# A recommendation tower on one core: TensorE's passes as one loop body, ids broadcast by DMA, Gram quarters back to back

**Profile.** One profiled execution on the slowest core, in us unless ns is written; L12 is line 12 of the kernel. 1 busy time (PEld: TensorE's weight loads), 2 busy tenths in 40 slices (PEclk: granted clock), 3 DMA queues, 4 the chain that ended last, 5 costly groups with the idle time before them and its releaser, 6 DMA issues.

```text
span 414.4 us, 14826 instructions
## 1 busy us (share of the span) xinstructions
PE 372.1 (90%) x6552; PEld 336.3 (81%) x6552; DVE 243.4 (59%) x273; ACT 152.6 (37%) x337; POOL 250.7 (60%) x266
## 2 busy tenths in 40 slices
PE   0688577999999999999999999999999999999685
PEld 0687466988898899988899898988898889989575
DVE  6698764684279724784179725794179725781212
ACT  3454432352333532342323532352333532352321
POOL 6777777777775477727775477737776477720000
PEclk9979979999999999999999999999999999999989
DMA  7996122212221122102221122112221022110000
GB/s 203 259 296 223 47 53 55 59 47 61 54 54 47 27 61 56 51 22 59 55 54 47 27 55 56 51 28 54 54 55 51 22 61 54 51 27 3 3 3 1
DMA packets 13904, 26.37 MB, mean 64 GB/s; under 512 B 6957, under 2 KB 7725, under 8 KB 13711
## 3 DMA queue, kind: packets, MB, share of 16 engines
q0 software_dynamic: 8192, 16.79, 15.5%
q1 hardware_dynamic: 5636, 8.62, 7.7%
q10 hardware_dynamic: 20, 0.08, 0.1%
HBM read 25.47 MB, written 0.01 MB: 61 GB/s over the span
## 4 chain that ended last, share of the span: by engine, by line
PE 85%; issue 5%; DMA 3%; ACT 3%; DVE 2%; SPq 1%; ACTq 0%
PE oh_ps L598 39%; PE work_ps L627 13%; PE work_ps L690 8%; PE tr_ps L609 7%; PE work_ps L701 6%; PE work_ps L683 3%; PE work_ps L642 3%; DMA emb<-table 3%; PE ids_ps L579 3%; ACT emb_t L320 2%; DVE onehot L454 2%; SPq L227 1%; PE work_ps L668 1%; PE work_ps L660 1%; PE work_ps L664 1%
## 5 line engine op out<-in xcount | busy, mean ns | idle before, releaser
L273 POOL DMA_INDIRECT emb<-table,ids_sb x256 | 249.7, 975 | 114.6 <-issue 82.6
L454 DVE TENSOR_TENSOR onehot<-ids_ps,row_f 125x1024 fp32r<-125x1024 f32 (+1 forms) x160 | 189.1, 1243 | 69.1 <-PE ids_ps L579 69.1
L598 PE MATMUL oh_ps<-onehot,hi 125*128 125x256 f32 x656 | 173.9, 301 | 13.0 <-DVE lo L467 5.9
L598 PE MATMUL oh_ps<-onehot,lo 125*128 125x256 f32 x656 | 165.2, 287 | 0.3 <-issue 0.3
L598 PEld LDWEIGHTS oh_ps<-onehot,hi 125*128 125x128 f32 x656 | 127.9, 195 | 24.8 <-issue 16.1
L598 PEld LDWEIGHTS oh_ps<-onehot,lo 125*128 125x128 f32 x656 | 128.5, 196 | 0.5 <-issue 0.5
L304 ACT ACTIVATE emb_t<-oh_ps 128x256 f32<-128x256 f32 x80 | 49.5, 638 | 110.8 <-PE oh_ps L598 110.8
L627 PE MATMUL work_ps<-emb_t 128*32 128x26 f32 x4096 | 54.6, 195 | 8.4 <-issue 4.0
L627 PEld LDWEIGHTS work_ps<-emb_t 128*32 128x32 f32 x4096 | 45.4, 110 | 18.4 <-issue 11.1
L325 ACT ACTIVATE gram<-work_ps 128x416 f32<-128x416 f32 x32 | 16.6, 518 | 97.4 <-PE work_ps L627 97.4
L494 DVE SCALAR_TENSOR_TENSOR top_in<-work_ps,top_in 128x512 fp32r<-128x512 f32 x16 | 11.1, 691 | 65.9 <-ACT top_in L347 65.7
(11 more groups left out here) (56 smaller groups left out, 209.8 us busy)
## 6 DMA issues: line engine op xcount, KB each, us to landing
emb<-table,ids_sb POOLq DMA_INDIRECT x256, 2.5
emb_t<-table SPq DMA_DIRECT2D x6, 448.0 KB
dense_sb<-dense_t SPq DMA_DIRECT2D x1, 1024.0 KB, 20.6
emb<-table SPq DMA_DIRECT2D x2, 448.0 KB
gram<-w SPq DMA_DIRECT2D x1, 768.0 KB, 5.1
pairs<-table SPq DMA_DIRECT2D x1, 560.0 KB
pairs<-w SPq DMA_DIRECT2D x1, 512.0 KB, 3.9
gram<-table SPq DMA_DIRECT2D x1, 448.0 KB
```

Source lines behind the costliest of these rows:

```text
L273: pool.indirect_dma_start(emb[:, i, s, :], None, tables[t], bass.IndirectOffsetOnAxis(ap=ids_sb[:, i, t:t + 1], axis=0),).then_inc(gathere ...
L454: dve.tensor_tensor(onehot[:, n % ONEHOT_BUFFERS, 0:h, :], ids_ps[0:CHUNK_ROWS, u % 2, :].unsqueeze(1).to_broadcast([CHUNK_ROWS, h, PAIR]) ...
L598: mm = pe.matmul(oh_ps[u % 2][:, 0, :], part[:, CHUNK_BASE[u] + chunk, :], onehot[:, (HALVES * u + s) % ONEHOT_BUFFERS, c, :], start=chunk ...
```

**Timings so far.**

| what | value |
|---|---|
| time, median of 3 runs | 415.15 us (414.54 to 416.17) |
| profiled execution, its own time / span | 416.24 / 414.4 us |
| granted TensorE clock, mean | 0.979 |
| TensorE busy | 372.1 us, 90% of the span |
| VectorE / ScalarE / GpSimd busy | 243.4 / 152.6 / 250.7 us |
| instructions executed | 14826 |
| HBM read | 25.47 MB |

**Task.**

```python
e = jnp.stack([tbl_0[ids[:, 0]], ..., tbl_25[ids[:, 25]]], axis=1)        # 2048 x 26 x 128
combined = jnp.concatenate([r_dense_output[:, None, :], e], axis=1)       # 2048 x 27 x 128
interactions = jnp.einsum('bfd,bgd->bfg', combined, combined)
iu, ju = jnp.triu_indices(27, k=1)
z = jnp.concatenate([r_dense_output, interactions[:, iu, ju]], axis=1)
h = jnp.concatenate([z, r_dense_output], axis=1)
h = jnp.maximum(h @ W_top1 + b_top1, 0.0)     # 607 x 512
h = jnp.maximum(h @ W_top2 + b_top2, 0.0)     # 512 x 256
y = h @ W_top3                                # 256 x 1
```

**Patch.** TensorE's eight passes become one loop (`Fori(0, STEPS)`) whose body holds work of passes b, b-1 and b-2 under guards (`If`). The semaphores that the first pass would have no predecessor for are raised at the start by `AHEAD`. The other engines' first pass stays apart and their later passes are one loop, with guards on VectorE. `spread` is gone: SyncE broadcasts the ids of two tables to 128 partitions by DMA, into SBUF, five DMAs a pass; the row numbers move from SBUF to PSUM. The dense input is loaded by pass. The four Gram quarters stand back to back at the end of a pass, in banks 2, 0, 2, 1. Transposes, turns and the layers move to other places in the pass; the odd turns are moved by VectorE.

```diff
-IN_EMB_T = 6
+AHEAD = 2
+IN_EMB_T = 7
-H2_BANK, GRAM_BANK = 0, 2
+H2_BANK = 0
+GRAM_BANK = [[2, 0], [2, 1]]
 # SyncE
+            def spread_ids(b, k):
+                sp.dma_start(ids_b[:, 2 * k:2 * k + 2, :], ids_t[bass.ds(b, 1), 2 * k:2 * k + 2, :].to_broadcast([P, 2, PAIR]))\
+                  .then_inc(ids_b_ready[k], 16)
 # GpSimd, in the loop
-                    pool.wait_ge(transposed, b * (2 * NG) + ((i + 1) * NG - 2 * NG))
                     for g in range(NG):
+                        if g % 2 == 0:
+                            pool.wait_ge(transposed, b * (2 * NG) + (i * NG + g + 2 - 2 * NG))
                         gather(i, g)
 # VectorE
-                    ids_ps[0:CHUNK_ROWS, u % 2, :].unsqueeze(1).to_broadcast([CHUNK_ROWS, h, PAIR]),
+                    ids_b[0:CHUNK_ROWS, u, :].unsqueeze(1).to_broadcast([CHUNK_ROWS, h, PAIR]),
...
+            with dve.Fori(1, STEPS) as b:
+                make_table(b, 2)
+                make_table(b, 3)
+                take_turn(b - 1, 1)
+                make_table(b, 4)
+                take_turn(b - 1, 3)
+                make_table(b, 5)
+                with dve.If(b > 1):
+                    last_layer(b - 2)
+                make_table(b, 6)
+                make_table(b, 7)
+                for f in range(2):
+                    pairs_lo(b - 1, f)
+                make_table(b, 8)
+                make_table(b, 9)
+                relu_lo(b - 1, 0)
+                with dve.If(b < LAST):
+                    make_table(b + 1, 0)
+                relu_lo(b - 1, 1)
+                dense_lo(b)
+                with dve.If(b < LAST):
+                    make_table(b + 1, 1)
 # TensorE
-            def spread(b, u):
-                for k in range(2):
-                    mm = pe.matmul(ids_ps[:, k, :], pick[:, u + k:u + k + 1].to_broadcast([ONE, P]),
-                                   ids_f[:, bass.ds(b * PAIR, PAIR)], start=True, stop=True)
-                mm.then_inc(ids_spread, 1)
...
-            for b in range(1, STEPS):
-                step(b, b == LAST)
+            with pe.Fori(0, STEPS) as b:
+                unit(b, 0)
+                transposes(b, 0, 0)
+                transposes(b, 0, 1)
+                unit(b, 1)
+                transposes(b, 0, 2)
+                transposes(b, 0, 3)
+                unit(b, 2)
+                with pe.If(b > 0):
+                    turn(b - 1, 0)
+                    turn(b - 1, 1)
+                unit(b, 3)
+                with pe.If(b > 0):
+                    turn(b - 1, 2)
+                    turn(b - 1, 3)
+                unit(b, 4)
+                with pe.If(b > 1):
+                    pe.wait_ge(pairs_act, b * len(TURNS_ACT) + AHEAD)
+                    second(b - 2)
+                unit(b, 5)
+                with pe.If(b > 0):
+                    turn_pairs(b - 1)
+                unit(b, 6)
+                unit(b, 7)
+                transposes(b, 1, 0)
+                transposes(b, 1, 1)
+                unit(b, 8)
+                transposes(b, 1, 2)
+                transposes(b, 1, 3)
+                with pe.If(b > 0):
+                    first(b - 1, 0)
+                unit(b, 9)
+                with pe.If(b > 0):
+                    first(b - 1, 1)
+                for i in range(2):
+                    for u in range(2):
+                        gram_products(b, i, u)
+            for n in range(NT):
+                turn(LAST, n)
+            pe.wait_ge(pairs_act, STEPS * len(TURNS_ACT) + AHEAD)
+            second(LAST - 1)
+            turn_pairs(LAST)
+            for f in range(2):
+                first(LAST, f)
             second(LAST)
```

More of the change, by code:

```diff
@@ L68 @@
 H1_BANK = [0, 1]
-H2_BANK, GRAM_BANK = 0, 2
+H2_BANK = 0
+GRAM_BANK = [[2, 0], [2, 1]]
 SPLIT_PRODUCTS = [(0, 0), (1, 0), (0, 1)]
-IN_EMB_T = 6
-IN_EMB, IN_GRAM, IN_PAIRS = IN_EMB_T + 2, IN_EMB_T + 3, IN_EMB_T + 4
-LAST_TURNS_DVE = (1, 3)
+AHEAD = 2
+IN_EMB_T = 7
+TURNS_ACT, TURNS_DVE = [n for n in range(NT) if n % 2 == 0], [n for n in range(NT) if n % 2]
 def pair_base(m):
@@ L108, in build @@
         onehot = sb("onehot", [CHUNK_ROWS, ONEHOT_BUFFERS, max(HALF), PAIR], f32r)
[L109 to L110 removed]
+        ids_b = sb("ids_b", [P, ONE, PAIR], i32)
         row_i = {c: sb(f"row_i{c}", [P, c], i32) for c in sorted(set(CHUNKS))}
[L112 removed]
         ident = sb("ident", [P, P])
@@ L126, in build @@
         y_pair = sb("y_pair", [P, 2])
-        y_sb = sb("y_sb", [P, TILES])
-        dense_in = [top_in[:, 0, a, :] for a in range(2)]
+        y_sb = sb("y_sb", [P, 2 * AHEAD + TILES])
         pairs_in = [top_in[:, 1:4, a, :] for a in range(2)]
@@ L158, in build @@
         table_ready = [sem(f"table_ready{u}") for u in range(ONE)]
-        ids_t_ready = sem("ids_t_ready")
+        ids_b_ready = [sem(f"ids_b_ready{k}") for k in range(ONE // 2)]
         dense_ready = sem("dense_ready")
         w1_ready = sem("w1_ready")
+        w1_dense_ready = sem("w1_dense_ready")
         w2_ready = sem("w2_ready")
@@ L231, in _ @@
                 load_table(u)
-                if u == 1:
+                if u == 3:
                     load_ids(1, 1)
+                if u % 2 and u + 1 < ONE:
+                    spread_ids(0, (u + 1) // 2)
+            load_dense(0)
+            sp.dma_start(w1_raw, w1[D:D + 3 * P, :].rearrange("(k p) n -> p k n", p=P)).then_inc(w1_ready, 16)
+            sp.dma_start(w1_dense, w1[0:D, :]).then_inc(w1_dense_ready, 16)
+            sp.dma_start(w1_twice[:, :], w1[D + 3 * P:D + 3 * P + D, :]).then_inc(w1_dense_ready, 16)
             sp.dma_start(b2_sb[:, :], b2.rearrange("(a n) -> a n", a=1).to_broadcast([P, H2])).then_inc(vectors_ready, 16)
@@ L236, in _ @@
               .then_inc(vectors_ready, 16)
[L238 to L245, removed]
+            sp.wait_ge(lo_made, ONE)
             sp.dma_start(w2_raw, w2.rearrange("(k p) n -> p k n", p=P)).then_inc(w2_ready, 16)
             with sp.Fori(1, STEPS) as b:
[L249 to L252, removed]
+                for k in range(2):
+                    sp.wait_ge(onehot_ready, b * UNIT_HALVES + ((2 * k + 2) * HALVES - UNIT_HALVES))
+                    spread_ids(b, k)
+                for g in range(NG):
+                    sp.wait_ge(gathered[0][g], b * (16 * GROUP))
+                load_ids(b * 2, 0)
+                for k in range(2, ONE // 2):
+                    sp.wait_ge(onehot_ready, b * UNIT_HALVES + ((2 * k + 2) * HALVES - UNIT_HALVES))
+                    spread_ids(b, k)
+                for g in range(NG):
+                    sp.wait_ge(gathered[1][g], b * (16 * GROUP))
+                load_ids(b * 2 + 1, 1)
+                sp.wait_ge(dense_put, b)
+                sp.wait_ge(dense_lo_made, b)
+                load_dense(b)
             sp.wait_ge(y_made, STEPS + 1)
-            sp.dma_start(y.rearrange("(p t) o -> p (t o)", t=TILES), y_sb[:, :]).then_inc(y_stored, 16)
+            sp.dma_start(y.rearrange("(p t) o -> p (t o)", t=TILES), y_sb[:, 2 * AHEAD:]).then_inc(y_stored, 16)
             sp.wait_ge(y_stored, 16)
@@ L279, in _ @@
                 pool.wait_ge(ids_ready[i], 16)
-                if i == 1:
-                    pool.wait_ge(lo_made, IN_EMB)
                 for g in range(NG):
+                    if i == 1 and g % 2 == 0:
+                        pool.wait_ge(lo_made, IN_EMB_T + g // 2 + 1)
+                        pool.sem_inc(gather_begun, 1)
                     gather(i, g)
@@ L348, in relu_hi @@
                    .then_inc(h1_hi_made, 1)
-            for u in range(IN_EMB_T + 1):
+            for u in range(IN_EMB_T):
                 table_hi(u)
@@ L353, in _ @@
             for u in range(ONE):
+                if u + IN_EMB_T < ONE:
+                    table_hi(u + IN_EMB_T)
                 take_onehot(0, u)
[L355 to L361, removed]
+                if u == 0:
+                    take_slots(0, 0, 0)
+                    take_slots(0, 0, 1)
@@ new lines, in _ @@
+                if u == 1:
+                    take_slots(0, 0, 2)
+                    take_slots(0, 0, 3)
+                if u == 3:
+                    act.wait_ge(w1_ready, 16)
+                    act.activation(w1_sb[0][:, 0:3, :], w1_raw, ACT.Copy).then_inc(w_hi_made, 1)
+                if u == 7:
+                    act.wait_ge(pads_made, 1)
+                    put_dense(0)
+                    dense_hi(0)
+                    take_slots(0, 1, 0)
+                    take_slots(0, 1, 1)
@@ L366, in _ @@
             act.wait_ge(w2_ready, 16)
             act.activation(w2_sb[0][:, :, :], w2_raw, ACT.Copy).then_inc(w_hi_made, 1)
[L369 to L381, removed]
+            act.wait_ge(columns_made, 2)
@@ L382, in step @@
+            with act.Fori(1, STEPS) as b:
+                take_onehot(b, 0)
+                take_slots(b, 0, 0)
+                take_slots(b, 0, 1)
+                take_onehot(b, 1)
+                take_slots(b, 0, 2)
+                take_slots(b, 0, 3)
```

(216 more changed lines are left out.)

100 lines of the change are left out of this document (54 added, 46 removed).

**After the run.** Faster: a run takes 3.4% less time than it did.

The kernel after takes 401.9 us (median of 10, 400.44 to 403.53) against 415.46 us for the kernel before, run beside it. The ratio is 0.966, with a 95% interval of 0.963 to 0.969: 3.4% faster. The profiled execution has a span of 398.3 us against 414.4 us. In these two executions the loss of the start and the gains of the middle and the end add up to 16.1 us; the medians differ by 13.6 us.

What follows compares the result with a forecast made beforehand. The prediction held the kernel bound by TensorE's in-order queue, busy 90% of the span. From 415.15 us it took 14.4 (spreads) and 3 (tail) and added 7 (jump, guards): 404.75, rounded to 404.5 us, range 393 to 417 us.

Steps and rivals of the forecast that it cites:

- the spreads left TensorE's queue: TensorE's queue: removing five spreads a pass saves 2.05 us a pass, 14.4 us over the seven passes behind the first.
- The jump and the guards: TensorE's loop: the jump back and its guards add an estimated 1 us a pass, 7 us in all.
- The strongest way to the other side: TensorE's queue runs dry at each jump and guard: 3.5 us of branches a pass, 422 us; slower had chance 0.16.
- VectorE's stall: VectorE's turns and last layer, ahead of one-hots TensorE needs, stall it about 1 us a pass, as much as before.
- The first pass: Held by VectorE and gathers, it ends at about the same time; broadcasts' extra bytes replace the dense input's.
- The tail: Around the last Gram quarters, earlier transposes and different banks remove waits of 0.90, 0.61 and 1.77 us: about 3 us.

**Why the prediction was right, and where it was not.**

The forecast was 404.5 us and faster; 401.9 us was measured. The direction and its main reason were right. Smaller terms were wrong both ways and nearly cancelled: that the number came within 2.6 us is in part luck.

**The main cause: the spreads left TensorE's queue.** The kernel is bound by TensorE's in-order queue, and each pass spent five pairs of products there on copying ids across partitions. I had read 0.41 us a spread from one gap in the timeline, 2.05 us a pass, 14.4 us in all. With the spreads put back alone, the new kernel took 417.05 us, 15.2 us more, slightly above the kernel before, and 2.1 us more a pass. With the spreads replaced alone in the old kernel, it took 403.05 us, 12.9 us less than the old kernel beside it (415.97 us), and 2.9 us less a pass. Both say that this one part is the gain, and that the rest of the change nets to about nothing. The price that I had was right for the new order and too low for the old one.

**The jump and the guards: 7 us forecast, about 2 us found.** I had no row for them and took 1 us a pass. The profile after shows seven waits of at most 0.3 us at the first product of a pass, 2.2 us in all. From the last Gram product of a pass to the first product of the next it is 0.50 us with the loop and 0.16 us with the passes written out, so a jump costs about 0.35 us. The guards show nothing: the layers and turns behind them take 8.9 and 2.7 us a pass, 9.1 and 2.8 before. The strongest way to the other side, 3.5 us of branches a pass, did not come about. The loop is worth much in this order, in fact: with the passes written out the same kernel took 451.46 us. Its trace has 23 waits at the quarters that no other engine ended, 41.9 us in all, which fits four quarters of 256 small instructions back to back running out of fetched code: a packet of code holds about one quarter.

The Trainium skill (Runtime: NRT & Kernel Launch, Instruction fetch mechanics) says that TensorE's instruction memory holds 2048 instructions. The 7 packets fetched with the loop, against 51 with the passes written out, agree with it: a pass has some 1,600 weight loads and products (12,944 / 8). The same section of the Trainium skill says that a taken branch to code outside the fetched window has to wait for that code, one reason why kernels prefer to be unrolled. By this the written-out kernel should have won, and here the loop won by 49.6 us: the measurement decides.

**VectorE's stall: no change forecast, at most 0.7 us a pass found.** I held that VectorE's added work would stall TensorE for 1 us a pass, as much as before. The units take 20.8 us in the new order and 20.1 us in the old order with broadcast ids. The difference is in short breaks of about 0.1 us at the starts of units and of their halves. Which of them are VectorE's was not tried.

**The first pass: no change forecast, a loss found.** I held that it would end at the same time, because its gathers start as before. Unit 9 of the second pass ends at 95.6 us in the kernel before and at 103.4 us in the one after, of which about 4.6 us are transposes and half a first layer that it does earlier: some 3 us lost, though two passes of spreads are gone. The step that failed is that I looked at when the gathers start and neither at when the quarters can begin nor at how fast they run. With all transposes done, the second quarter of the first pass begins at 58.65 us before and at 61.08 us after. And the four quarters take 13.0 us, against 9.6 us before and 8.2 to 8.7 us in the middle passes. In this one pass of the loop the code is fetched as it runs: the waits of 1.32, 2.02 and 1.59 us ended by issue are in it, and the granted clock from 62.77 us to their end fell to 0.64.

**The tail: 3 us forecast, about 6 us found.** After unit 9 of the last pass the kernel before needs 39.7 us and the one after 28.9 us; less the same 4.6 us of moved work, 6.2 us are gained. I had the three waits of 0.90, 0.61 and 1.77 us, and they are gone. I missed a fourth of 0.47 us at the transposes, and above all that the 13 turns behind these waits ran at half the clock. TensorE's timeline, before and after (start us, us, instruction, idle before):

```profile
395.64 3.00 PE L642 MATMUL work_ps<-ident,gram 128*128 128x128 f32 x13 [0.71 <-ACT gram L325]
...
377.86 1.61 PE L641 MATMUL work_ps<-ident,gram 128*128 128x128 f32 x13 [0.70 <-ACT gram L341]
```

The granted clock was 0.50 over the first row and 1.00 over the second. Before the first row TensorE had been busy for 1.17 of 3.6 us, before the second it had worked without a break but for the 0.70 us. This part rests on the two traces alone.

**What the quarters cost back to back was not in the sum at all.** With other work between them the four took 7.3 us a pass, back to back 8.5 us with the jump behind them, and the transposes in pairs gave 1.0 us back. The old order with broadcast ids needs 43.7 us a pass, the new one 44.3 us. With all quarters in one bank the new order would have lost the gain: 415.77 us.

**All together, in the two traces.** Up to unit 9 of the second pass 3.2 us are lost, in the six passes from there on 13.1 us are gained (279.3 us before, 266.2 after), and behind them 6.2 us.

**What to carry to other kernels.**

Work that only copies or spreads data does not belong on the queue that sets the time, if a DMA can do it off the path: price it from one product's start to the next, which counts the breaks too, and over whole passes: one gap gave 2.05 us a pass, and whole passes gave 2.1 us in one order and 2.9 us in the other. Before you place many tiny instructions back to back, ask whether their code is already on the engine; a loop body that stays there makes such a stretch possible, and the first pass, which still fetches it, shows what it would cost. And when a change bundles five things, undo the suspected one alone and do it alone: here the two gave 15.2 and 12.9 us of a change worth 13.6 us, and the rest turned out to cancel.

**What the runs showed of the hardware that I had not expected.**

The same 512 products of 26 columns take 8.2 us while GpSimd gathers at full rate, 5.2 us with one gather in four, and 4.65 us in the last pass, where it has ended, all at a granted clock of 1.00. That is 3 us a pass, more than the change brings; by which path the gathers slow them stays open. Broadcasts of 256 KB, five a pass, cost nothing from the second pass on: with 35 of the 40 left out the kernel took 402.95 us. A jump back over a body of some 1,600 instructions cost about 0.35 us.
